# A new order of projection parts and maxima tiles between the steps of an attention kernel

### Which function is being tuned?

```python
x_norm = group_norm32(x, gamma, beta)              # 32 groups
qkv = jnp.einsum('oc,bchw->bohw', w_qkv, x_norm) + b_qkv[None, :, None, None]
q, k, v = jnp.split(qkv, 3, axis=1)                # each (b, H, d, n)
attn = jnp.einsum('bhdn,bhdm->bhnm', q, k) * d ** (-0.5)
attn = jax.nn.softmax(attn, axis=-1)
out = jnp.einsum('bhnm,bhdm->bhdn', attn, v).reshape(b, c, h, w)
proj = jnp.einsum('oc,bchw->bohw', w_proj, out) + b_proj[None, :, None, None]
return x + proj
```

### What was edited?

The tiles of maxima move from steps 7 to 14 to steps 6 to 13, two a step as before, and their cast from step 15 to 14; the transpose stays at 15. Projection parts are dealt anew: some (`V_LEAD`, `Y_LEAD`) now stand ahead of the first maxima tile of steps 7, 9, 11 and 13, and the first part of the queries and keys of the pair after next moves to step 13. The special order of the output projection in the first pair of an image is gone; for it the outputs of the last pair of an image are turned in halves, the first at steps 0 and 1. The normalisation of the next images is done in halves, and it and the group statistics have new places. No matmul is added or dropped.

```diff
-        QK_PARTS = {14: ((0, 0),), 15: ((0, 1), (0, 2)), 0: ((1, 0),), 1: ((1, 1), (1, 2)),
+        QK_PARTS = {13: ((0, 0),), 14: ((0, 1),), 15: ((0, 2),), 0: ((1, 0),), 1: ((1, 1), (1, 2)),
                     2: ((2, 0),), 3: ((2, 1), (2, 2)), 4: ((3, 0),), 5: ((3, 1), (3, 2))}
+        QK_NEXT = 13
         QK_EVAC = {0: 0, 2: 1, 4: 2, 6: 3}
-        V_PARTS = {5: range(0, 2), 6: range(2, 6), 7: range(6, 8), 9: range(8, 10), 10: range(10, 13), 11: range(13, 16)}
+        V_LEAD = {7: (6,)}
+        V_PARTS = {5: (0, 1), 6: (2, 3, 4, 5), 7: (7,), 9: (8, 9), 10: (10, 11, 12), 11: (13, 14, 15)}
         V_EVAC = {8: 0, 12: 1}
-        MAX_TILES = {t: (2 * (t - 7), 2 * (t - 7) + 1) for t in range(7, 15)}
-        MX_CAST_AT, MX_TR_AT, MX_COPY_AT = 15, 15, 0
+        MAX_TILES = {t: (2 * (t - 6), 2 * (t - 6) + 1) for t in range(6, 14)}
+        MX_CAST_AT, MX_TR_AT, MX_COPY_AT = 14, 15, 0
...
-        OT_AT = (7, 8)
-        Y_PARTS = {7: ((0, 0),), 8: ((0, 1),), 9: ((0, 2),), 12: ((1, 0),), 13: ((1, 1), (1, 2))}
+        OT_AT, HALF_OT_AT = (7, 8), ((0, 1), (7, 8))
+        Y_LEAD = {9: ((0, 2),), 11: ((1, 0),), 13: ((1, 2),)}
+        Y_PARTS = {7: ((0, 0),), 8: ((0, 1),), 12: ((1, 1),)}
         Y_END = {10: 0, 14: 1}
-        Y_PARTS_FIRST = {7: ((0, 0),), 8: ((0, 1),), 11: ((0, 2),), 13: ((1, 0), (1, 1), (1, 2))}
-        Y_END_FIRST = {12: 0, 14: 1}
...
-        MOST_AT = {(LAST, 2): (0, 0), (LAST, 4): (1, 0), (LAST, 6): (2, 0), (LAST, 8): (3, 0),
+        MOST_AT = {(LAST, 3): (0, 0), (LAST, 5): (1, 0), (LAST, 7): (2, 0), (LAST, 9): (3, 0),
                    (LAST, 11): (0, 1), (LAST, 13): (1, 1), (LAST, 15): (2, 1), (LAST + 1, 1): (3, 1)}
...
-        XS_AT = ((0, 9), (1, 5), (1, 11), (2, 5))
-        X_HI_AT = ((0, 10), (1, 8), (1, 12), (2, 8))
-        X_LO_AT = (((0, 13), (0, 15)), ((1, 9), (1, 10)), ((1, 13), (1, 15)), ((2, 9), (2, 11)))
-        STATS_AT = ((1, 3), (2, 3), (2, 7), (2, 15))
-        CHANNEL_AT, MEAN_AT = (2, 15), (3, 1)
-        RSTD_AT = ((3, 5), (3, 5), (3, 7), (3, 9), (3, 9))
-        FIRST_STATS_AT = ((0, 1), (0, 1), (0, 3), (0, 3))
-        FIRST_CHANNEL_AT, FIRST_MEAN_AT = (0, 3), (0, 3)
+        XS_AT = (((0, 5), (0, 5)), ((1, 5), (1, 5)), ((1, 12), (1, 14)), ((2, 5), (2, 5)))
+        X_HI_AT = ((0, 7), (1, 7), (1, 15), (2, 7))
+        X_LO_AT = (((1, 0), (1, 1)), ((1, 8), (1, 10)), ((2, 0), (2, 1)), ((2, 8), (2, 10)))
+        STATS_AT = ((1, 3), (2, 3), (2, 6), (3, 1))
+        CHANNEL_AT, MEAN_AT = (3, 1), (3, 2)
+        RSTD_AT = ((3, 7), (3, 7), (3, 8), (3, 10), (3, 10))
+        XS_FIRST, X_HI_FIRST, X_LO_FIRST = (((0, 9), (0, 9)), *XS_AT[1:]), ((0, 10), *X_HI_AT[1:]), (((0, 13), (0, 15)), *X_LO_AT[1:])
+        FIRST_STATS_AT = ((0, 0), (0, 0), (0, 1), (0, 1))
+        FIRST_CHANNEL_AT, FIRST_MEAN_AT = (0, 1), (0, 2)
         FIRST_RSTD_AT = ((0, 7),) * 5
+        def halved(pair):
+            return pair % PAIRS == PAIRS - 1 or pair == ALL_PAIRS - 2
+        def placed(pair, half):
+            count = OT_PLACED * sum(halved(i) == halved(pair) for i in range(pair + 1))
+            return (ot_half[half] if halved(pair) else ot_placed), count
...
-                if t in OT_AT and 0 < g < LAST:
+                if g > 0 and not halved(g - 1) and t in OT_AT:
                     transpose_outputs(g - 1, OT_AT.index(t))
                 for half in range(HALVES):
-                    if (g, half) in ((LAST, 0), (LAST, 1), (LAST + 1, 0)) and t in HALF_OT_AT[half]:
+                    if g > 0 and halved(g - 1) and t in HALF_OT_AT[half] and (g, half) != (ALL_PAIRS, 1):
                         transpose_half(g - 1, HALF_OT_AT[half].index(t), half)
...
+            def next_values(g, t, parts):
+                for part in parts:
+                    if part == 0:
+                        wait(pe, qk_lo, 4 * (g + 1) + 3)
+                    elif part == NT:
+                        wait(pe, v_ready, 2 * (g + 1) + 1)
+                    project_v(g + 1, part, G[0])
+            def last_projection(g, b, p, parts):
+                for half, part in parts:
+                    if half == part == 0:
+                        wait(pe, qk_lo, 4 * (g + 1) + 4 if g + 1 < ALL_PAIRS else 0)
+                        wait(pe, y_evac, 2 * CT * (b - 1) + 2 * p)
+                        wait(pe, *placed(PAIRS * b - 2, 0))
+                    elif part == 0:
+                        wait(pe, y_evac, 2 * CT * (b - 1) + 2 * p + 1)
+                    elif part == 2:
+                        wait(pe, *placed(PAIRS * b - 1, half))
+                    project_out(b - 1, 2 * p + half, part, G[1])
...
+                if has_next:
+                    next_values(g, t, V_LEAD.get(t, ()))
+                if 0 < b < BATCH:
+                    last_projection(g, b, p, Y_LEAD.get(t, ()))
...
-                if t < 14 and has_next:
+                if t < QK_NEXT and has_next:
...
-                    for part in V_PARTS.get(t, ()):
-                        if part == 0:
-                            wait(pe, qk_lo, 4 * (g + 1) + 3)
-                        elif part == NT:
-                            wait(pe, v_ready, 2 * (g + 1) + 1)
-                        project_v(g + 1, part, G[0])
+                    next_values(g, t, V_PARTS.get(t, ()))
                 if 0 < b < BATCH:
-                    for half, part in (Y_PARTS if p else Y_PARTS_FIRST).get(t, ()):
-                        if half == part == 0:
-                            wait(pe, qk_lo, 4 * (g + 1) + 4 if has_next else 0)
-                            wait(pe, y_evac, 2 * CT * (b - 1) + 2 * p)
-                            wait(pe, ot_placed, OT_PLACED * (PAIRS * b - 1))
-                        elif part == 0:
-                            wait(pe, y_evac, 2 * CT * (b - 1) + 2 * p + 1)
-                        elif half == 0 and part == 2:
-                            wait(pe, ot_placed, OT_PLACED * PAIRS * b)
-                        project_out(b - 1, 2 * p + half, part, G[1])
+                    last_projection(g, b, p, Y_PARTS.get(t, ()))
...
-                    if (p, t) == behind(mean_at, 1):
+                    if (p, t) == behind(mean_at, 2):
...
-            def normalise(b, t):
+            def normalise(b, t, half):
+                cols = slice(half * BANK, (half + 1) * BANK)
                 wait(dve, xh_ready, 2 * (CT * b + t - (b == 0)))
-                nc.vector.tensor_scalar(xs_of(b, t)[:, :], xin[:, t, :], gn[:, GMEAN, t:t + 1], gn[:, RSTD, t:t + 1],
+                nc.vector.tensor_scalar(xs_of(b, t)[:, cols], xin[:, t, cols], gn[:, GMEAN, t:t + 1], gn[:, RSTD, t:t + 1],
                                         ALU.subtract, ALU.mult).then_inc(xs_done, 1)
...
-                    if (p, t) == behind(mean_at, 2):
+                    if (p, t) == behind(mean_at, 1):
+                        group_deviation(nb, gn_ps)
+                    if (p, t) == behind(mean_at, 3):
                         group_variance(nb, gn_ps)
```

More of the change, by code:

```diff
@@ L194, in groupnorm_attention @@
         on_hi, on_lo, ot_placed = sem("on_hi"), sem("on_lo"), sem("ot_placed")
+        ot_half = [sem("ot_half0"), sem("ot_half1")]
         OT_PLACED = 2 * 16
-        ot_last = [sem("ot_last0"), sem("ot_last1")]
         end_turned, end_hi, end_lo = sem("end_turned"), sem("end_hi"), sem("end_lo")
@@ L240, in groupnorm_attention @@
         RES_LOAD_AT, STORE_AT = 1, 15
         LAST = ALL_PAIRS - 1
-        MOST_AT = {(LAST, 2): (0, 0), (LAST, 4): (1, 0), (LAST, 6): (2, 0), (LAST, 8): (3, 0),
+        MOST_AT = {(LAST, 3): (0, 0), (LAST, 5): (1, 0), (LAST, 7): (2, 0), (LAST, 9): (3, 0),
                    (LAST, 11): (0, 1), (LAST, 13): (1, 1), (LAST, 15): (2, 1), (LAST + 1, 1): (3, 1)}
         BIAS_AT = {(LAST - 1, 1): 0, (LAST - 1, 2): 1, (LAST - 1, 5): 2, (LAST - 1, 6): 3}
-        HALF_OT_AT = ((0, 1), OT_AT)
         MOST = list(MOST_AT.values())
@@ L274, in bank_of, with xs_at @@
             return G[group % 2]
+        def xs_at(b):
+            return XS_AT if b else XS_FIRST
         def behind(pos, steps):
@@ L335, in load_x @@
             def load_x(b, t):
-                wait(sp, xs_done, CT * (b - 1) + t + 1)
+                wait(sp, xs_done, HALVES * (CT * (b - 1) + t + 1))
                 sp.dma_start(xin[:, t, :], x_d[b, t]).then_inc(x_loaded[t], 16)
@@ L350, in transpose_half @@
                     "p (t n) -> p t n", n=P)
-                sp.dma_start_transpose(dst, onh[:, part, tiles, :].rearrange("p t n -> p (t n)")).then_inc(ot_last[half], 16)
+                sp.dma_start_transpose(dst, onh[:, part, tiles, :].rearrange("p t n -> p (t n)")).then_inc(ot_half[half], 16)
             def turn_hi(n):
@@ L444, in _ @@
                     store(b - 1, p, yb[:, :])
-                if (p, t - 1) in XS_AT and b + 2 < BATCH:
-                    load_x(b + 2, XS_AT.index((p, t - 1)))
+                for i in range(CT):
+                    if (p, t) == behind(xs_at(b)[i][1], 1) and b + 2 < BATCH:
+                        load_x(b + 2, i)
```

(45 more changed lines are left out.)

### What does the profiler show before the change?

One profiled execution on the slowest core, in us unless ns is written; L12 is line 12 of the kernel. 1 busy time (PEld: TensorE's weight loads), 2 busy tenths in 40 slices (PEclk: granted clock), 3 DMA queues, 4 the chain that ended last, 5 costly groups with the idle time before them and its releaser, 6 DMA issues.

```text
span 3453.0 us, 100998 instructions
## 1 busy us (share of the span) xinstructions
PE 3303.4 (96%) x40728; PEld 2030.5 (59%) x40728; DVE 2289.3 (66%) x4002; ACT 2770.8 (80%) x4094; POOL 2570.9 (74%) x2235
## 2 busy tenths in 40 slices
PE   3899999999999999999999999999999999999998
PEld 2555566566566566565565565665665665665665
DVE  7776675766766676675766767666666766756664
ACT  4688878788788788888888788788888888788785
POOL 5477777777777777777777777777777777777776
PEclk7999999999999999999999999999999999999999
DMA  3587877778787897787877788787877887777785
GB/s 104 97 152 129 163 146 150 161 151 156 147 159 154 143 168 144 155 155 148 155 153 157 144 160 156 144 167 144 157 153 150 156 149 160 142 151 143 136 153 127
DMA packets 1342545, 512.65 MB, mean 148 GB/s; under 512 B 1241472, under 2 KB 1290624, under 8 KB 1342080
## 3 DMA queue, kind: packets, MB, share of 16 engines
q1 hardware_dynamic: 1342080, 506.19, 76.9%
HBM read 69.74 MB, written 33.55 MB: 30 GB/s over the span
## 4 chain that ended last, share of the span: by engine, by line
PE 86%; DVE 10%; issue 2%; ACT 1%; POOL 0%; SPq 0%; DMA 0%; DVEq 0%; ACTq 0%; POOLq 0%
PE G L478 17%; PE F L557 12%; PE G L606 9%; PE G L508 9%; PE M L520 7%; PE O L563 7%; PE O L565 6%; PE O L564 6%; PE S L537 6%; PE S L538 6%; DVE mx L1037 2%; DVE fmx L1027 1%; DVE xh L1001 1%; DVE yb L1082 1%; DVE bnst L940 1%
## 5 line engine op out<-in xcount | busy, mean ns | idle before, releaser
L1390 POOL TENSOR_TENSOR flo<-f,fhi 128x512 f16<-128x512 f32 x1024 | 1184.1, 1178 | 495.8 <-ACT f L847 491.8
L1383 POOL TENSOR_TENSOR plo<-p,phi 128x512 f16<-128x512 f32 x1024 | 1212.5, 1184 | 343.4 <-ACT p L836 341.6
L1027 DVE TENSOR_REDUCE fmx<-F 128x1 f32<-128x1024 f32 x512 | 625.7, 1222 | 610.7 <-PE F L557 609.9
L1037 DVE TENSOR_REDUCE mx<-M 128x1 f32<-128x512 f32 x1016 | 699.0, 688 | 383.3 <-PE M L520 382.5
L836 ACT ACTIVATE phi<-S 128x512 f16<-128x512 f32 x1024 | 621.3, 607 | 351.4 <-PE S L538 351.3
L478 PE MATMUL G<-xh,wT 128*128 128x512 f16 x3072 | 748.7, 380 | 5.4 <-DVE xh L1001 5.4
L836 ACT ACTIVATE p<-S 128x512 f32<-128x512 f32 x1024 | 623.6, 609 | 0.0
L845 ACT ACTIVATE fhi<-F,fbias 128x1024 f16<-128x1024 f32 x512 | 572.6, 1118 | 29.7 <-DVE fbias L1029 29.6
L847 ACT ACTIVATE f<-F,fbias 128x1024 f32<-128x1024 f32 x512 | 576.2, 1125 | 0.0
L557 PE MATMUL F<-qk 128*128 128x512 f16 x2048 | 526.4, 379 | 4.9 <-ACT f L847 4.7
L563 PE MATMUL O<-vb,phi 128*128 128x65 f16 x4096 | 477.0, 194 | 2.0 <-POOL plo L1383 1.5
(11 more groups left out here) (133 smaller groups left out, 5446.6 us busy)
## 6 DMA issues: line engine op xcount, KB each, us to landing
xin<-in_x_dram SPq DMA_DIRECT2D x64, 512.0 KB, 4.3
qk<-qkhi SPq DMA_DIRECT2D x256, 128.0 KB, 3.0
qk<-qkhi SPq DMA_DIRECT2D x512, 64.0 KB, 2.1
yb<-in_x_dram SPq DMA_DIRECT2D x60, 512.0 KB, 3.7
out_dram<-yb SPq DMA_DIRECT2D x60, 512.0 KB, 3.0
qk<-qklo SPq DMA_DIRECT2D x128, 128.0 KB, 2.7
qk<-qklo SPq DMA_DIRECT2D x256, 64.0 KB, 2.2
fhiT<-fhi SPq DMA_TRANSPOSE x512, 3.1
```

The costliest lines, as they stand in the source:

```text
L1027: nc.vector.tensor_reduce(fmx[:, n % 2:n % 2 + 1], F[:, :], AX.X, ALU.max, negate=True).then_inc(f_max, 1)
L1037: nc.vector.reduce_max(mx2[:, t, half:half + 1], bank[:, :], AX.X).then_inc(reduced, 1)
L1383: nc.gpsimd.tensor_tensor(plo[:, s % 2, :], p32[:, s % 2, :], phi[:, s % 2, :], ALU.subtract).then_inc(plo_done, 1)
L1390: lo = nc.gpsimd.tensor_tensor(flo[:, n % 2, cols], f32[:, cols], fhi[:, n % 2, cols], ALU.subtract)
```

### What were the times without the change?

| what | before |
|---|---|
| median of three runs | 3456.91 us (3453.78 to 3457.22) |
| the profiled execution's own time | 3454.75 us |
| its span in the trace | 3453.0 us |
| TensorE busy | 3303.4 us, 96% |
| ScalarE busy | 2770.8 us, 80% |
| GpSimd busy | 2570.9 us, 74% |
| VectorE busy | 2289.3 us, 66% |
| TensorE in the chain that ended last | 86% |
| VectorE in it | 10% |

### What was expected?

TensorE, busy 96%, was taken as the bound; about 1.9 us removed per pair, less added waits, left 1.0 to 1.1 for 64 pairs, 64 to 70 us, plus a few us from the statistics: 3390 us, range 3350 to 3432.

### Did it help?

Change in run time: +1.3%.

The changed kernel took 3501.45 us (median of 4 runs, 3492.88 to 3507.41), the kernel before, timed beside it, 3455.35 us (3451.45 to 3457.22). The ratio is 1.0133, with a 95% interval of 1.0109 to 1.0157: slower by 46 us, where 65 us less had been forecast.

The account below looks back on a forecast made before the run.

Parts of the forecast that it names:

- TensorE bounds the kernel, so only its gaps count: Whole kernel: TensorE is busy 96% of the span, so time can only come from its gaps or new ones.
- The parts put ahead of the first tile at steps 9, 11 and 13, and the earlier cast, end waits: Maxima tiles and transpose: three waits of 0.3 to 0.5 us, 0.55 and 0.17 go, about 1.9 us a pair.
- new waits between the two tiles of steps 9 and 13: Fewer parts stand between the two maxima tiles there, adding waits near 0.35 us at step 9 and 0.17 at 13.
- The cast and the tile of step 14: Steps 14 and 15: cast a step ahead of the transpose saves 0.55 us, step 14's lost tile wait 0.17.
- The delay feared for step 10 from the lo split: Steps 8 and 10: halves of the lo split still delay a reduction in some pairs; no separate size given.
- Steps 14 and 15 become short, near 5.2 us, which costs about 0.3 us a pair of ScalarE's time: Steps 14 and 15 of a pair: near 5.2 us for both, what ScalarE needs there, adding about 0.3 us.
- VectorE's stop at the group statistics goes, a few us: Once per batch VectorE stops waiting before the group statistics: 39.0 us in 15 waits, mostly hidden, worth a few us.
- The rest of the work is the same: All work outside the listed gains and added waits stays unchanged, so no time was put for it.
- The way to the other side: Short steps 14, 15 and step 6's tile awaiting keys and queries: 1.5 us a pair lost, 3475 us; slower: 0.07.

### Why was the prediction wrong?

**The main cause.** The kernel became slower because the first maxima tile was moved to step 6, where it waits for copies of the next queries that SyncE's queue has not got to yet. TensorE lost 71.9 us at steps 6 and 7 in 56 pairs (its matmul starts stood that much further apart than their medians), where it had lost nothing. With the queries' copies issued one transpose earlier and two transposes of the outputs moved behind them, and nothing else touched, that loss fell to 9.6 us and the kernel took 3428.8 us in place of 3501.5. So 62.3 of the 71.9 us were the queue's; 56 were the waits themselves and some 6.5 came of the clock, granted at 0.50 for 3.4 us behind five of the longest waits. The wait needs two things at once: the tiles and their cast moved alone, on the kernel before, gave 3461.6 us, and the whole change with the tiles left at steps 7 to 14 and the cast at 15 gave 3402.4 us.

**TensorE bounds the kernel, so only its gaps count: right.** The distances between its matmul starts grew by 36 us in 64 pairs, and the span by 38. The busy time shows less, as its matmul ends are modelled: 3303.4 and 3302.3 us before and after, but 3287.5 for the same matmuls once SyncE's order was mended.

**The parts put ahead of the first tile at steps 9, 11 and 13, and the earlier cast, end waits: right in kind, two sizes off.** All together these were put at 1.9 us a pair, with 0.5 to come back as new waits between the two tiles of steps 9 and 13: 1.4 us net. Steps 8 to 15 measured 61.0 us in 56 pairs, 1.1 us a pair. Steps 8 to 13, put at 0.7 net, gave 0.89 (83.8 to 34.1 us). The cast and the tile of step 14, put at 0.72, gave 0.20 (16.6 to 5.3 us): the transpose's wait of 0.57 us, read from one pair, stood in 13 of the 56 pairs, in an image's third, as that pair was; in most of the others it was 0.09. That the total came as near as it did is in part luck. The new wait at steps 8 and 9 is there (18.1 to 24.5 us), and of the 43.8 us at 12 and 13, 9.6 are left. The delay feared for step 10 from the lo split didn't come: steps 10 and 11 went from 21.9 us to nothing.

**Steps 14 and 15 become short, near 5.2 us, which costs about 0.3 us a pair of ScalarE's time: right in the length, low in the cost, and ScalarE was the smaller part.** They take 5.17 us on average (6.67 before), by the starts of their units' matmuls. The waits came in the steps behind them: those of steps 0 to 5 rose from 8.0 to 28.7 us in 56 pairs, or by 27.9 us (0.50 a pair) when the 7.2 us of the next paragraph are counted out. About 13 us of them end with GpSimd, 7 with the copies of the maxima and 7 with ScalarE. With the tiles back at 7 to 14 and the cast at 15 the waits of steps 0 to 5 fell to 7.7, so 21.0 us, 0.37 a pair, hang on that move, by the short steps as it seems; with only SyncE's order mended they stayed at 27.7.

**VectorE's stop at the group statistics goes, a few us: right.** VectorE's 39.0 us of waits there left its list, and two waits of TensorE at steps 4 and 5 of an image's fourth pair, where those statistics stood, 7.2 us together in 13 images, are gone. With only the tiles and the cast moved they are still there.

**The rest of the work is the same: this step failed.** The sum put nothing for the first tile's wait for its inputs: it looked at the four engines that compute and let the queries be in place at step 6 as they had been at step 7. Measured in its place were the 71.9 us of steps 6 and 7, 1.28 us a pair, more than the whole gain forecast. SyncE was not counted at all, though the diff itself puts two more transposes ahead of the queries in an image's first pair, and takes 1.5 us out of steps 14 and 15, while SyncE's issues of a pair still take some 40 us, so that the queue falls back against TensorE. The way to the other side did name this wait, together with the short steps 14 and 15, at 1.5 us a pair for both; the two measured 1.78 (71.9 and 27.9 us in 56 pairs). Its sum was off as well: 1.5 us in 64 pairs are 96 us, which on 3390 gives 3486 us and not 3475. It was called the strongest rival, with a chance of 7% for a slower kernel, without a look at the queue's rows. Those showed it: in the kernel before, SyncE issued the queries' four copies from 1789.51 to 1792.02 us in one pair; the last, begun near 1791.4 and 2.1 us on its way, landed near 1793.5, and the unit of step 6 began at 1790.94. A tile 2.4 us into that step would have asked at 1793.3. In that pair there was no slack for an earlier tile even before the queue was lengthened, and over all pairs little: with the tiles and the cast moved alone, steps 6 and 7 cost 22.4 us, 14 of them for the queries.

So the sum reads: 61.0 us of gaps gained in 56 pairs, 7.2 more at steps 4 and 5, against 71.9 lost at steps 6 and 7 and 27.9 of new waits at steps 0 to 5: 31.6 us lost in 56 pairs, 36 in 64, and the span grew by 38.

The Trainium skill, on the page "DMA: Bandwidth & Descriptors", section "Rules for kernel authors", advises to issue a DMA early, do compute, and wait on its semaphore late. The traces agree: with the same copies issued one transpose earlier, and three in an image's first pair, the wait for them fell from 52.1 to 0.5 us. The same table says that spreading DMAs over several issuing engines gains no bandwidth and saves only the sequencer's issue time; issue time is what was short here, but no run of this case moved a copy to another engine.

**What stays open.** 9.6 us are left at steps 6 and 7 once SyncE's order is mended, 9.4 of them in an image's third pair, where the tile waits for VectorE. The statistics of one channel tile of an image to come, moved to that pair's step 6, stand between two reductions there in VectorE's order and take 1.28 us (at 1924.43 us in one pair); that is read from the program and the trace, and wasn't tried by itself. How the backlog outside an image's first pair divides between the shorter steps 14 and 15 and the moved loads of x wasn't measured either. Nor was the whole change run with both the tiles left at steps 7 to 14 and SyncE's order mended; at 3402.4 us 7.1 us were still lost at steps 6 and 7.

### What carries over to other kernels?

When a consumer is moved forward, list every input that it waits for and follow each one back to the queue that issues its DMA. SyncE's issues went out in the order of its program here, one behind the other, and such a queue can be full while the busy shares of all the compute engines say nothing of it. Count the issues between the data's readiness and its copy, at the time that each holds the queue. And where a large change mixes a gain with a loss, undo one part of it: here the rest of the change was worth 53 us, and the tiles' move, which came with it, cost 99, and still 26 once the queue's order was mended. Before a wait read in one pair is multiplied by all pairs, look at the same place in the others: the pairs of an image differ.

### What did the runs show of the hardware?

A DMA transpose of a unit's weights, issued by SyncE, held its queue for 1.26 us (median, of 1024 in each of the two kernels; a tenth of them took over 1.7, the longest 3.35), and a plain copy of the queries for 0.60 us, with 2.1 us from issue to landing. Sixteen such transposes take 20 us of the 52.6 that a pair of the changed kernel lasts on average, and all of SyncE's issues together about 40.

Halving a transpose saved no queue time: the half-size transposes of the outputs held the queue for 1.27 us (median of 66), the full-size ones for 1.33 (median of 94). An image's last outputs, turned by four half-size transposes in place of two whole ones, by these medians cost the queue 2.4 us more in each image.

Two of these transposes, 2.52 us of queue time, issued ahead of the queries' copies and not behind them, cost 2.7 us of TensorE's time in each image: with the queue full, the one passed into the other nearly whole.

TensorE's granted clock fell to 0.50 for 3.4 us behind five of the waits of 2.2 to 3.3 us at step 6, at 1.6 us of time each; in the trace with the queue's order mended, the longest wait for the queries was 0.5 us and no such stretch is left between 200 and 3380 us.
